# The window mask of a decoder's local attention moved from matmuls before the exponential to selections on GpSimd after it

## The chip, the cores and the metric

The kernel runs on one core of a Trainium2 chip. Its time is the device time of one execution in microseconds (us), lower is better. TensorE does the matmuls and transposes, ScalarE the activations, VectorE reductions and elementwise work, GpSimd (POOL in the rows) small elementwise work, SyncE issues the DMAs.

## The reference, cut to what matters

The whole computation is six layers on x of 16 x 256 x 256, a layer norm behind each. The change concerns the second, a local attention of 16 heads of 16 channels in which a query sees the keys at most 64 positions away:

```
scores = jnp.einsum('bhnqd,bhnkd->bhnqk', qb, kband) * math.sqrt(dk)
valid = (rel >= -W) & (rel <= W) & (kpos >= 0) & (kpos < s)        # W = 64
scores = jnp.where(valid[None, None], scores, neg)
attn = jax.nn.softmax(scores, axis=-1)
out = jnp.einsum('bhnqk,bhnkd->bhnqd', attn, vband)
```

## The kernel before

The program has four stages, one after the other on all engines. The first holds the first two layers and the router of the third, in a loop of 8 iterations (`PAIRS`) of two sequences of 256 tokens each. The second runs the third layer's experts (whose attention uses the same functions without a mask), the third the next two layers, the fourth the last mixture of experts.

**The local attention of one iteration** (`pe_attention`, `act_attention`, `dve_attention`) has 32 units (2 sequences x 16 heads) in 16 pairs `p` and 8 quads. Every score is computed twice. `scores(p)` computes queries x keys for the two heads of a pair: four mask matmuls (L177, `add_mask`, bf16, 384 columns: the mask added through an identity) and four score matmuls (L207), from which VectorE takes the negated row maximum (L395). Six pairs later (`LAG = 6`) `scores_t(p)` computes keys x queries: again four mask matmuls (L177), four that subtract the maximum (L230), four of the scores (L235). ScalarE takes the exponential of each head (L364) into `prob`, a ring of six heads, each with 2 tiles of 128 keys x 192 queries. `values(quad)` multiplies four heads of `prob` with the values and a column of ones (L253, 24 matmuls), so that the row sum comes out too; ScalarE copies the result out (L357, `keep_out`).

**The order of the work is written out by hand.** TensorE's step `i` is: `scores(i)` while `i < 16`; then with `t = i - 6`, `scores_t(t)`, which waits for the exponential of the first head of pair `t - 1`; then, at each even `t` from 2 on, `values(t // 2 - 1)`, which waits for the exponentials of both heads of pair `t - 1`; then at odd `i` the transposes of the maxima (L264) or of the output (L273, L428). `values(7)` comes behind the last step and is followed by the output projection (L682). ScalarE's order is the exponentials of a pair and, behind each second head of an even pair from the third on, `keep_out`, which waits for `values`:

```python
for n in range(UNITS):
    act.wait_ge(*a["scoresT"](it, n // 2 + 1))
    if n >= PROBS:
        act.wait_ge(*a["pv"](it, (n - PROBS) // 4 + 1))
    ...
    if n >= 5 and n % 4 == 1:
        keep_out(n // 4 - 1)
```

GpSimd has little to do in this stage: two reciprocal roots of 128x2 (L459) and one addition of 128x1024 (L934) ahead of the attention and one root of 128x4 behind it, in each iteration.

Of the kernel before, what the change touches and what calls it, by code (L numbers as in the profile page):

```python
# [9 lines left out]
ALU = mybir.AluOpType  # L10
# [3 lines left out]
P = 128  # L14
BATCH, SEQ, DIM = 16, 256, 256
# [15 lines left out]
BATCH_UNITS = 8  # L31
BATCHES = UNITS // BATCH_UNITS
LAG = 6
PROBS = 6
BLOCKS = HEADS // 2
HEAD_PAIRS = UNITS // 2
BATCH_PAIRS = BATCH_UNITS // 2
# [24 lines left out]
def build(nc, d, out):  # L62
    with ExitStack() as ctx:
# [94 lines left out]
        def rows_of(j):  # L158

            return slice(64 * j, 64 * j + 64)  # L160
# [10 lines left out]
        def pe_attention(pe, it, a, mask, win, project_out, early_out, stacking=True, beside=None, between=None):  # L171
            slot_of = lambda t: slice(t * SEQ, t * SEQ + win)

            def add_mask(bank, j, half):

                r, turned = rows_of(j), (j + half) % 2
                pe.matmul(PS[:, bank, :].rearrange("p (t k) -> p t k", t=2)[:, :, 0:win], identity_turned[r, turned, :],  # L177
                          mask[r, turned, :, :],
                          start=(half == 0), stop=False)
# [33 lines left out]
            def scores_t(p):  # L213

                s, g, slot = p // BLOCKS, p % BLOCKS, p // BATCH_PAIRS % 2
                if p >= 1:
                    pe.wait_ge(*a["exp"](it, 2 * p - 1))
                bank = [4 + (2 * p + j) % 3 for j in range(2)]
                if mask is not None:
                    for half in range(2):  # L220
                        for j in range(2):
                            add_mask(bank[j], j, half)
                for j in range(2):
                    r, n = rows_of(j), (2 * p + j) % BATCH_UNITS
                    if win == SEQ:
                        pe.matmul(PS[:, bank[j], :].rearrange("p (k q) -> p k q", k=2), pick_head[r, n, :],  # L226
                                  maxT[r, slot, :].unsqueeze(1).to_broadcast([64, 2, SEQ]), start=(mask is None), stop=False)
                    else:
                        for kt in range(2):
                            pe.matmul(PS[:, bank[j], slot_of(kt)], pick_head[r, n, :], maxT[r, slot, columns_of(win, kt)],  # L230
                                      start=(mask is None), stop=False)
                for kt in range(2):
                    for j in range(2):
                        queries = columns_of(win, kt)
                        last = pe.matmul(PS[:, bank[j], slot_of(kt)],  # L235
                                         stacked_k[rows_of(j), g, s * SEQ + kt * P:s * SEQ + (kt + 1) * P],
                                         stacked_q[rows_of(j), g, s * SEQ + queries.start:s * SEQ + queries.stop],
                                         start=False, stop=(kt == 1))
                last.then_inc(a["scoresT"].sem, 1)

            def values(quad):


                pe.wait_ge(*a["exp"](it, 4 * quad + 4))
                if quad >= 1:
                    pe.wait_ge(*a["pvout"](it, quad))
                first, both = SEQ - win, 2 * win - SEQ
                for kt, start, col, width in ((0, True, 0, win), (1, False, first, both), (1, True, win, first)):
                    for n in range(4 * quad, 4 * quad + 4):
                        s, h = n // HEADS, n % HEADS  # L250
                        if width:
                            skip = col - kt * first
                            last = pe.matmul(PS[32 * (h % 4):32 * (h % 4) + 32, 7, col:col + width], V1[:, 2 * s + kt, h, :],  # L253
                                             prob[:, n % PROBS, kt, skip:skip + width], start=start, stop=(kt == 1))
                last.then_inc(a["pv"].sem, 1)
# [200 lines left out]
        def pool_rstd(pool, it, var_ready, rstd_ready, k=1, tiles=TILES, first=0):  # L456
# [60 lines left out]
        logit_exp = sb1("logit_exp", [1, 2, 6])  # L517
        logit_sum = sb1("logit_sum", [1, 2])
        chosen_weight = sb1("chosen_weight", [1, 4])

        weights_loaded = signal("weights_loaded", 0)
        in1 = signal("in1", 48)
# [4 lines left out]
            "y2", "x1b", "x2", "x2turned", "x2T", "mean", "meanT",  # L527
            "logits", "top", "lexp", "chosen", "spread", "chosen_out")}
        att1 = attention_signals()
        stored1 = signal("stored1", 32, base=32)  # L530

        window_stage = big[:, 0:2, :].rearrange("p b f -> p (b f)")[:, 0:4 * WINDOW_KEYS]
# [394 lines left out]
        def pool_phase1(pool):  # L927
            pool.wait_ge(weights_loaded.sem, WEIGHTS1)
            pool.wait_ge(*consts_ready(0, 1))
            with pool.Fori(0, PAIRS) as it:  # L930
                for s in range(2):
                    pool_rstd(pool, it, one["var"], one["rstd"], s + 1, 2, 2 * s)
                pool.wait_ge(*one["x1"](it, 2))
                pool.tensor_tensor(xb[:, :, :], xn[:, :, :], wo_b[:, :].unsqueeze(1).to_broadcast([P, TILES, DIM]),  # L934
                                   ALU.add).then_inc(one["x1b"].sem, 1)
                pool_rstd(pool, it, one["var"], one["rstd"], 3)


# [907 lines left out]
        four = {n: signal(f"e_{n}", STEPS, base) for n, base in  # L1846
                (("gu", 0), ("silu", 0), ("hidden", 2), ("high", 0), ("low", 0), ("down", 0), ("added", 2))}
        four_ln = {n: three[n].after(PAIRS, 1) for n in ("var", "rstd")}
        four_ln["out"] = signal("z_out", 1)
        stored4 = stored3.after(PAIRS, 16)  # L1850
        group_slot = (xT, cT)

# [380 lines left out]
```

## Time and profile before

| what | value |
|---|---|
| median of 3 runs | 4582.36 us (4580.63 to 4583.11) |
| profiled execution, its own time | 4581.73 us |
| profiled execution, span from first to last instruction | 4579.9 us |
| mean granted TensorE clock | 0.87 of 2.4 GHz |
| TensorE busy | 3762.2 us, 82% of the span |
| VectorE busy | 2409.2 us, 53% |
| ScalarE busy | 1394.9 us, 30% |
| GpSimd busy | 721.6 us, 16% |
| first stage (8 iterations) | until about 1125 us |

Busy time overlaps between engines. The ends of matmuls are modelled, so that a group's time reads longer than the distance to the next group's start: for TensorE the distances between starts are the safer measure.

### The profile page before, as it was taken

The numbers are of one execution on the slowest core, as the hardware profiler recorded it, in microseconds if no ns is written. First come the engines' busy times: TensorE is split into PE (matmuls) and PEld (weight loads), VectorE is DVE, ScalarE is ACT, GpSimd is POOL, SyncE is SP. The second block draws the span as 40 slices with busy tenths as digits, with TensorE's granted clock in tenths as the row PEclk, the third lists the DMA queues.
The fourth block names the chain that finished last, engine by engine and source line by source line (L and its number), as shares of the span: only waits on it lengthen the run. The fifth ranks groups of instructions, "written<-read, shape, count | busy, mean of one in ns | idle before, by whom it ended". The sixth has DMA issues, their size and how long they took to land.

```text
span 4579.9 us, 66164 instructions
## 1 busy us (share of the span) xinstructions
PE 3762.2 (82%) x23936; PEld 2976.5 (65%) x23936; DVE 2409.2 (53%) x5229; ACT 1394.9 (30%) x2627; POOL 721.6 (16%) x598
## 2 busy tenths in 40 slices
PE   5777777776688988898898677777769999999995
PEld 3555555555466666666676555555558888888884
DVE  4545555553355555555556344444455555555556
ACT  1333332332334334334333122222223333333331
POOL 0000000000111111111111000000013333333332
PEclk8888888888799999998998766666679999999997
DMA  2000000001665766766665100101030000000001
GB/s 77 10 24 24 15 24 24 10 24 63 139 185 161 154 185 165 152 184 168 151 181 136 37 28 28 46 33 33 24 102 14 10 14 10 10 14 10 14 7 37
DMA packets 143668, 312.44 MB, mean 68 GB/s; under 512 B 19514, under 2 KB 65594, under 8 KB 135362
## 3 DMA queue, kind: packets, MB, share of 16 engines
q1 hardware_dynamic: 143554, 310.73, 24.9%
q8 instruction: 94, 1.54, 0.1%
q14 instruction: 20, 0.16, 0.0%
HBM read 247.22 MB, written 63.47 MB: 68 GB/s over the span
## 4 chain that ended last, share of the span: by engine, by line
issue 64%; PE 28%; POOL 5%; DVE 1%; DMA 1%; SPq 1%; ACT 0%; POOLq 0%; DVEq 0%; ACTq 0%
PE PS L1900 16%; PE PS L1911 8%; POOL rstd L459 1%; POOL k_low L1302 1%; POOL xb L1319 1%; POOL xb L1311 1%; POOL q_low L1302 1%; PE PS L1122 1%; PE PS L1133 1%; POOL hvar L1815 1%; POOL xb L934 0%; PE PS L253 0%; PE PS L226 0%; SPq L568 0%; DVE neg_max L395 0%
## 5 line engine op out<-in xcount | busy, mean ns | idle before, releaser
L395 DVE TENSOR_REDUCE neg_max<-PS 128x4 f32<-128x1024 f32 (+1 forms) x384 | 433.2, 1132 | 239.9 <-PE PS L207 237.1
L459 POOL TENSOR_TENSOR rstd<-var_eps,minus_half 128x2 f32<-128x2 f32 (+1 forms) x136 | 103.6, 762 | 2464.5 <-DVE var_eps L448 2464.5
L364 ACT ACTIVATE prob<-PS 128x512 f32<-128x512 f32 (+1 forms) x768 | 389.9, 560 | 305.1 <-PE PS L235 304.0
L1982 DVE SCALAR_TENSOR_TENSOR acc<-PS,route,acc 128x256 f32<-128x256 f32 x1088 | 451.2, 477 | 52.8 <-PE PS L1911 47.8
L2023 POOL TENSOR_TENSOR h_low<-hidden_t,h_high 128x512 fp32r<-128x512 f32 x272 | 351.9, 1294 | 736.6 <-ACT h_high L1948 736.6
L1900 PE MATMUL PS<-x_high,w_high 128*128 128x512 f32 x1088 | 427.8, 393 | 26.4 <-DVEq L2001 26.4
L1900 PE MATMUL PS<-x_low,w_high 128*128 128x512 f32 x1088 | 427.5, 393 | 0.0
L1900 PE MATMUL PS<-x_high,w_low 128*128 128x512 f32 x1088 | 424.1, 390 | 0.0
L1973 DVE TENSOR_TENSOR hidden_t<-silu_g,PS 128x512 f32<-128x512 f32 x272 | 187.2, 688 | 435.4 <-ACT silu_g L1946 435.4
L1946 ACT ACTIVATE silu_g<-PS 128x512 f32<-128x512 f32 x272 | 162.4, 597 | 554.6 <-PE PS L1900 554.6
L1911 PE MATMUL PS<-w_high,h_low 128*128 128x256 f32 x1088 | 307.9, 283 | 0.0
L1911 PE MATMUL PS<-w_low,h_high 128*128 128x256 f32 x1088 | 307.8, 283 | 0.0
L1911 PE MATMUL PS<-w_high,h_high 128*128 128x256 f32 x1088 | 306.5, 282 | 0.6 <-POOL h_low L2023 0.6
L207 PE MATMUL PS<-stacked_k,stacked_q 64*128 64x256 f32 (+1 forms) x1536 | 204.3, 351 | 81.7 <-DVE neg_max L395 47.5
L1122 PE MATMUL PS<-xnT,w_up 128*128 128x256 f32 x1024 | 229.6, 382 | 22.0 <-ACT xnT L435 22.0
L1900 PEld LDWEIGHTS PS<-x_high,w_high 128*128 128x128 f32 x1088 | 206.1, 189 | 62.3 <-issue 26.5
L207 PEld LDWEIGHTS PS<-stacked_k,stacked_q 64*128 64x128 f32 x1536 | 139.4, 212 | 155.8 <-issue 85.1
L1948 ACT ACTIVATE h_high<-hidden_t 128x512 fp32r<-128x512 f32 x272 | 172.0, 632 | 216.0 <-DVE hidden_t L1973 216.0
L1900 PEld LDWEIGHTS PS<-x_high,w_low 128*128 128x128 f32 x1088 | 205.0, 188 | 44.8
L1122 PEld LDWEIGHTS PS<-xnT,w_up 128*128 128x128 f32 x1024 | 191.9, 190 | 54.4 <-ACT xnT L435 29.6
L1900 PEld LDWEIGHTS PS<-x_low,w_high 128*128 128x128 f32 x1088 | 206.0, 189 | 32.5
L1133 PE MATMUL PS<-w_down,prob 128*128 128x256 f32 x1024 | 223.6, 379 | 0.0
(320 smaller groups left out, 6999.7 us busy)
## 6 DMA issues: line engine op xcount, KB each, us to landing
w_down<-in_f_down SPq DMA_DIRECT2D x32, 1408.0 KB, 9.5
w_up<-in_f_up SPq DMA_DIRECT2D x32, 1028.0 KB, 10.2
w_qkv<-in_f_qkv SPq DMA_DIRECT2D x32, 898.0 KB, 12.0
w_out<-in_f_out SPq DMA_DIRECT2D x32, 640.0 KB, 13.9
stacked_q<-scratch_q_high SPq DMA_DIRECT2D x64, 256.0 KB, 8.0
stacked_k<-scratch_k_high SPq DMA_DIRECT2D x64, 256.0 KB, 16.1
w_expert<-in_experts SPq DMA_DIRECT2D x34, 384.0 KB, 3.0
cT<-in_ctxT SPq DMA_DIRECT2D x16, 512.0 KB, 4.8
```

What stands on the lines that cost most here:

```text
L207: last = pe.matmul(PS[:, base + j, slot_of(qt)], stacked_q[rows_of(j), g, s * SEQ + qt * P:s * SEQ + (qt + 1) * P], stacked_k[rows_of(j), ...
L364: act.activation(prob[:, n % PROBS, :, 0:win], src, ACT.Exp, scale=scale).then_inc(a["exp"].sem, 1)
L395: dve.tensor_reduce(neg_max[:, h:h + 2, :].rearrange("p h q -> p (h q)"), src, AX.X, ALU.max, negate=True).then_inc(a["max"].sem, 1)
L1122: last = pe.matmul(PS[:, 4 * e + blk // 2, (blk % 2) * SEQ:(blk % 2 + 1) * SEQ], w_up[:, e, ki * DFF + blk * P:ki * DFF + (blk + 1) * P], ...
L1133: last = pe.matmul(PS[:, DOWN_BANK[e], tt * DIM:(tt + 1) * DIM], hidden2(e, ki)[:, tokens(tt)], w_down[:, e, ki * DIM:(ki + 1) * DIM], sta ...
L1900: last = pe.matmul(PS[:, 2 * (n % 2) + m, :], w[:, j, col:col + INNER], x_half[:, ki, g * TOK:(g + 1) * TOK], start=(ki == 0 and k == 0), ...
L1911: last = pe.matmul(PS[:, 4 + 2 * (n % 2) + t // 2, (t % 2) * DIM:(t % 2 + 1) * DIM], h_half[:, n % SLOTS, tokens(t)], w[:, j, 2 * KT * INN ...
L1946: act.activation(silu_g[:, n % 2, :], PS[:, 2 * (n % 2), :], ACT.Silu).then_inc(four["silu"].sem, 1)
L1948: act.activation(h_high[:, n % SLOTS, :], hidden_t[:, n % 2, :], ACT.Copy).then_inc(four["high"].sem, 1)
L1973: dve.tensor_tensor(hidden_t[:, n % 2, :], silu_g[:, n % 2, :], PS[:, 2 * (n % 2) + 1, :], ALU.mult)\
L1982: last = dve.scalar_tensor_tensor(out=acc[:, tile, :], in0=PS[:, 4 + 2 * (n % 2) + t // 2, (t % 2) * DIM:(t % 2 + 1) * DIM], scalar=route4 ...
L2023: pool.tensor_tensor(h_low[:, n % SLOTS, :], hidden_t[:, n % 2, :], h_high[:, n % SLOTS, :].bitcast(F32), ALU.subtract).then_inc(four["low ...
```

## The change

It touches only the first stage's attention, the ring that the attentions share, and one semaphore's use.

1. In `scores_t` the four mask matmuls of a pair are left out. The matmuls that subtract the maximum now open the accumulation, and for the window they are issued by tile of keys (head 0, head 1, then the scores of both, then the next tile) and no more head by head. `scores` keeps its mask, so the maximum is still that of the keys within reach.
2. For each quad GpSimd waits for its four exponentials, does an addition of 128x1 (`near_started`), waits for that, sets the probabilities of keys too far on one side to zero (`affine_select` over 4 heads x 2 tiles x 192 queries, 1536 elements in each partition, in place), waits for that, and does the same for the other side. The second selection raises the new signal `near`.
3. `values` waits for `near` of its quad in place of the exponentials where there is a mask.
4. `PROBS` goes from 6 to 8 (the buffer has eight heads already).
5. The last stage's `out` signal takes over the semaphore of another, to make room for `near`.

```diff
@@ -31,7 +31,7 @@
 BATCH_UNITS = 8
 BATCHES = UNITS // BATCH_UNITS
 LAG = 6
-PROBS = 6
+PROBS = 8
 BLOCKS = HEADS // 2
 HEAD_PAIRS = UNITS // 2
 BATCH_PAIRS = BATCH_UNITS // 2
@@ -216,32 +216,37 @@
                 if p >= 1:
                     pe.wait_ge(*a["exp"](it, 2 * p - 1))
                 bank = [4 + (2 * p + j) % 3 for j in range(2)]
-                if mask is not None:
-                    for half in range(2):
+                def subtract_max(j, kts):
+                    r, n = rows_of(j), (2 * p + j) % BATCH_UNITS
+                    if len(kts) == 2:
+                        pe.matmul(PS[:, bank[j], :].rearrange("p (k q) -> p k q", k=2), pick_head[r, n, :],
+                                  maxT[r, slot, :].unsqueeze(1).to_broadcast([64, 2, SEQ]), start=True, stop=False)
+                    else:
+                        pe.matmul(PS[:, bank[j], slot_of(kts[0])], pick_head[r, n, :],
+                                  maxT[r, slot, columns_of(win, kts[0])], start=True, stop=False)
+
+                if win == SEQ:
+                    for j in range(2):
+                        subtract_max(j, (0, 1))
+                for kt in range(2):
+                    if win != SEQ:
                         for j in range(2):
-                            add_mask(bank[j], j, half)
-                for j in range(2):
-                    r, n = rows_of(j), (2 * p + j) % BATCH_UNITS
-                    if win == SEQ:
-                        pe.matmul(PS[:, bank[j], :].rearrange("p (k q) -> p k q", k=2), pick_head[r, n, :],
-                                  maxT[r, slot, :].unsqueeze(1).to_broadcast([64, 2, SEQ]), start=(mask is None), stop=False)
-                    else:
-                        for kt in range(2):
-                            pe.matmul(PS[:, bank[j], slot_of(kt)], pick_head[r, n, :], maxT[r, slot, columns_of(win, kt)],
-                                      start=(mask is None), stop=False)
-                for kt in range(2):
+                            subtract_max(j, (kt,))
                     for j in range(2):
                         queries = columns_of(win, kt)
                         last = pe.matmul(PS[:, bank[j], slot_of(kt)],
                                          stacked_k[rows_of(j), g, s * SEQ + kt * P:s * SEQ + (kt + 1) * P],
                                          stacked_q[rows_of(j), g, s * SEQ + queries.start:s * SEQ + queries.stop],
-                                         start=False, stop=(kt == 1))
+                                         start=False, stop=(win != SEQ or kt == 1))
                 last.then_inc(a["scoresT"].sem, 1)
 
             def values(quad):
 
 
-                pe.wait_ge(*a["exp"](it, 4 * quad + 4))
+                if mask is None:
+                    pe.wait_ge(*a["exp"](it, 4 * quad + 4))
+                else:
+                    pe.wait_ge(*a["near"](it, quad + 1))
                 if quad >= 1:
                     pe.wait_ge(*a["pvout"](it, quad))
                 first, both = SEQ - win, 2 * win - SEQ
@@ -517,6 +522,7 @@
         logit_exp = sb1("logit_exp", [1, 2, 6])
         logit_sum = sb1("logit_sum", [1, 2])
         chosen_weight = sb1("chosen_weight", [1, 4])
+        near_started = sb1("near_started", [P, 1])
 
         weights_loaded = signal("weights_loaded", 0)
         in1 = signal("in1", 48)
@@ -527,6 +533,7 @@
             "y2", "x1b", "x2", "x2turned", "x2T", "mean", "meanT",
             "logits", "top", "lexp", "chosen", "spread", "chosen_out")}
         att1 = attention_signals()
+        att1["near"] = signal("att_near", QUADS)
         stored1 = signal("stored1", 32, base=32)
 
         window_stage = big[:, 0:2, :].rearrange("p b f -> p (b f)")[:, 0:4 * WINDOW_KEYS]
@@ -927,12 +934,24 @@
         def pool_phase1(pool):
             pool.wait_ge(weights_loaded.sem, WEIGHTS1)
             pool.wait_ge(*consts_ready(0, 1))
+            nothing = pool.to_reg(0.0)
             with pool.Fori(0, PAIRS) as it:
+                restart(pool, pool_chain)
                 for s in range(2):
                     pool_rstd(pool, it, one["var"], one["rstd"], s + 1, 2, 2 * s)
                 pool.wait_ge(*one["x1"](it, 2))
                 pool.tensor_tensor(xb[:, :, :], xn[:, :, :], wo_b[:, :].unsqueeze(1).to_broadcast([P, TILES, DIM]),
                                    ALU.add).then_inc(one["x1b"].sem, 1)
+                for quad in range(QUADS):
+                    pool.wait_ge(*att1["exp"](it, 4 * quad + 4))
+                    near = prob[:, 4 * (quad % 2):4 * (quad % 2) + 4, :, 0:WINDOW_KEYS]
+                    link(pool, pool_chain, pool.tensor_tensor(near_started[:, :], minus_half[:, 0:1], minus_half[:, 0:1], ALU.add))
+                    link(pool, pool_chain, pool.affine_select(
+                        near, near, [[0, 4], [WINDOW, 2], [-1, WINDOW_KEYS]], ALU.is_ge, nothing, base=WINDOW,
+                        channel_multiplier=1))
+                    pool.affine_select(
+                        near, near, [[0, 4], [-WINDOW, 2], [1, WINDOW_KEYS]], ALU.is_ge, nothing, base=WINDOW,
+                        channel_multiplier=-1).then_inc(att1["near"].sem, 1)
                 pool_rstd(pool, it, one["var"], one["rstd"], 3)
 
 
@@ -1846,7 +1865,7 @@
         four = {n: signal(f"e_{n}", STEPS, base) for n, base in
                 (("gu", 0), ("silu", 0), ("hidden", 2), ("high", 0), ("low", 0), ("down", 0), ("added", 2))}
         four_ln = {n: three[n].after(PAIRS, 1) for n in ("var", "rstd")}
-        four_ln["out"] = signal("z_out", 1)
+        four_ln["out"] = one["top"].after(PAIRS, 1)
         stored4 = stored3.after(PAIRS, 16)
         group_slot = (xT, cT)
```

## Rows read from the trace of the kernel before

**Rows 1.** The page, parts 1 and 2: busy time, and busy tenths in 40 slices
```profile
PE 3762.2 (82%) x23936; PEld 2976.5 (65%) x23936; DVE 2409.2 (53%) x5229; ACT 1394.9 (30%) x2627; POOL 721.6 (16%) x598
...
POOL 0000000000111111111111000000013333333332
```

**Rows 2.** Windows: start:end, length, busy us (instructions), granted clock, DMA share, GB/s
```profile
1.00:1105.00 1104.00, 805.15 (x6550) 605.50 (x6551) 563.96 (x1068) 354.68 (x623) 38.11 (x31) 0.87 0.07 24
382.00:384.00 2.00, 2.00 (x14) 1.70 (x15) 0.86 (x1) 0.00 (x0) 0.00 (x0) 0.50 0.00 0
393.50:422.70 29.20, 27.43 (x460) 21.74 (x460) 12.93 (x21) 16.76 (x40) 0.00 (x0) 1.00 0.01 2
422.70:432.00 9.30, 7.44 (x53) 5.98 (x54) 1.05 (x2) 0.98 (x2) 0.00 (x0) 0.86 0.00 0
```

**Rows 3.** Timeline of TensorE, third iteration: start us, us, operation, count, idle before
```profile
393.56 0.50 PE L177 MATMUL PS<-window_mask,identity_turned 64*128 64x384 bf16 x4
...
401.52 0.86 PE L253 MATMUL PS<-prob,V 128*32 128x192 f32 x24
402.31 0.50 PE L177 MATMUL PS<-window_mask,identity_turned 64*128 64x384 bf16 x4
...
402.86 0.50 PE L177 MATMUL PS<-window_mask,identity_turned 64*128 64x384 bf16 x4
403.06 0.50 PE L230 MATMUL PS<-maxT,pick_head 64*128 64x192 f32 x4
403.39 0.39 PE L235 MATMUL PS<-stacked_q,stacked_k 64*128 64x192 f32 x4
403.62 0.50 PE L177 MATMUL PS<-window_mask,identity_turned 64*128 64x384 bf16 x4
...
404.37 0.50 PE L177 MATMUL PS<-window_mask,identity_turned 64*128 64x384 bf16 x4
...
405.22 0.86 PE L253 MATMUL PS<-prob,V 128*32 128x192 f32 x24
...
422.65 0.86 PE L253 MATMUL PS<-prob,V 128*32 128x192 f32 x24 [1.04 <-ACT prob L364]
```

**Rows 4.** Timeline of ScalarE, the same stretch
```profile
402.45 0.38 ACT L357 ACTIVATE qT<-PS 128x256 f32<-128x256 f32 x1
403.82 0.87 ACT L364 ACTIVATE prob<-PS 128x384 f32<-128x384 f32 x2 [0.99 <-PE PS L235]
405.33 0.87 ACT L364 ACTIVATE prob<-PS 128x384 f32<-128x384 f32 x2 [0.64 <-PE PS L235]
```

**Rows 5.** Groups of GpSimd by line and shape, whole span: count, busy us, mean ns
```profile
L2023 POOL TENSOR_TENSOR h_low<-hidden_t,h_high 128x512 fp32r<-128x512 f32 x272 | 351.9, 1294 | 736.6 <-ACT h_high L1948 736.6
L459 POOL TENSOR_TENSOR rstd<-var_eps,minus_half 128x2 f32<-128x2 f32 x112 | 79.4, 709 | 1712.8 <-DVE var_eps L448 1712.8
...
L459 POOL TENSOR_TENSOR rstd<-var_eps,minus_half 128x4 f32<-128x4 f32 x24 | 24.2, 1010 | 751.8 <-DVE var_eps L448 751.8
L934 POOL TENSOR_TENSOR xb<-xn,wo_b 128x1024 f32<-128x1024 f32 x8 | 18.8, 2346 | 6.8 <-DVE xn L452 6.8
```

**Rows 6.** Timeline of all engines, last stage, at a handover from ScalarE to GpSimd
```profile
3599.90 0.63 ACT L1948 ACTIVATE h_high<-hidden_t 128x512 fp32r<-128x512 f32 x1 [0.75 <-DVE hidden_t L1973]
...
3600.61 1.29 POOL L2023 TENSOR_TENSOR h_low<-hidden_t,h_high 128x512 fp32r<-128x512 f32 x1 [2.73 <-ACT h_high L1948]
```

**Rows 7.** Timeline of all engines, first stage, at a handover from GpSimd to VectorE
```profile
365.55 0.83 POOL L459 TENSOR_TENSOR rstd<-var_eps,minus_half 128x2 f32<-128x2 f32 x1 [1.20 <-DVE var_eps L448]
...
366.42 0.73 DVE L452 TENSOR_SCALAR xn<-rr,mv,rstd 128x256 f32<-128x256 f32 x2 [0.27 <-POOL rstd L459]
```

**Rows 8.** Timeline of TensorE at the start of the third iteration's attention
```profile
381.91 0.82 PE L177 MATMUL PS<-window_mask,identity_turned 64*128 64x384 bf16 x4 [1.42 <-DVE stacked_k L390]
382.25 0.85 PE L207 MATMUL PS<-stacked_k,stacked_q 64*128 64x192 f32 x4
382.88 0.70 PE L191 MATMUL PS<-q_high,stack_q 64*128 64x512 f32 x2
```

## The prediction, made before the changed kernel ran

> **What bounds the kernel now.** I read the page first [rows 1]: TensorE is the busiest engine, and GpSimd does almost nothing in the first stage, the one that changes. The windows [rows 2] then tell where in an iteration the change lies: in the attention of the third one, 393.50 to 422.70, TensorE's granted clock is 1.00, its full level of 2.4 GHz, ScalarE is busy 16.76 us of 29.20 and GpSimd 0.00. So the idle engine has room in sum; what counts is whether its new work lies in a chain. For that I read the two timelines [rows 3, 4] against the order written in the code.
>
> TensorE's steps follow each other closely. By the starts, `values` takes 402.31 - 401.52 = 0.79 us, `scores` 402.86 - 402.31 = 0.55, `scores_t` 403.62 - 402.86 = 0.76, of which the four masks are 403.06 - 402.86 = 0.20. ScalarE begins the exponentials 0.96 us after `scores_t` begins (402.86 to 403.82, again 404.37 to 405.33), so 0.20 behind its end, and needs 0.87 for both heads of a pair. The next `scores_t` begins 0.55 us after the pair's exponentials did (403.82 to 404.37), as it waits for the first head alone [rows 3, 4]. The stretch from the first `scores_t` to `values(7)` is 422.65 - 393.56 = 29.09 us, and its quads are 405.22 - 401.52 = 3.70 us apart in the middle [rows 3]. TensorE and the handovers to ScalarE share that time; nothing else bounds it.
>
> **The change, part by part.**
>
> *Masks out, new order in `scores_t`.* The masks are 0.20 us a pair. The four maximum matmuls take 0.33 (403.06 to 403.39), head by head, and the four score matmuls 0.23 (to 403.62), alternating between the heads [rows 3]. Issued alternately, both kinds may take 0.23, so `scores_t` comes to between 2 x 0.23 = 0.46 and 0.56. I take 0.50. Were nothing else changed, this would shorten TensorE's work by 16 x 0.26 = 4.2 us an iteration at most.
>
> *The selections: where they lie.* `values(q)` stands in TensorE's order ahead of `scores(i+1)` and `scores_t(t+1)`, and `near` of the next quad needs the exponentials of exactly that `scores_t(t+1)`. While GpSimd works on quad q, ScalarE can do one pair (`t`) and then stands in `keep_out`, which waits for `values(q)`. So nothing of quad q+1's second pair can be done beside quad q's selections: they are in series with TensorE and ScalarE, once a quad. The ring of eight doesn't loosen this. The ring's own wait was already met, since `keep_out` at head 5 waits for the same `values(0)` for which heads 6 to 9 do, and head 10 asks for what `keep_out` at head 9 has waited for. I cost the ring at nothing in all three stages' attentions, and the renamed semaphore too.
>
> Behind GpSimd's wait only its last root of the iteration is queued, which is needed after the attention. SyncE's loads wait for `xb` and the values, both ahead of it.
>
> *One quad after the change.* Call X the time from the fourth exponential's end to the start of `values`. From there to the next quad's fourth exponential: `values` 0.79, `scores` 0.55, `scores_t` 0.50, handover 0.20, two exponentials 0.87, together 2.91 us. From quad 4 on there is no `scores` left, which gives 2.36. The transposes at odd steps lie beside ScalarE's exponentials and GpSimd's selections. The first leg, from the first `scores_t` to the fourth exponential, is 0.50 + 0.20 + 0.55 + 0.50 + 0.20 + 0.87 = 2.82. The stretch becomes 2.82 + 4 x 2.91 + 3 x 2.36 + 8X = 21.54 + 8X, against 29.09 before: **8X - 7.55 us** more in each iteration. It pays only if X is under 0.94 us.
>
> *What X is.* ScalarE to GpSimd is 3600.61 - 3600.53 = 0.08 us [rows 6], and GpSimd to VectorE 0.04 [rows 7]; I take 0.10 to TensorE and 0.10 for each of GpSimd's two waits on itself, which no row shows. GpSimd's two-input operations cost 1294 ns for 512 elements and 2346 for 1024 [rows 5]: 2.05 ns an element and 0.24 us fixed. The small addition is thus 0.25. X = 0.08 + 0.25 + 3 x 0.10 + 2S = 0.63 + 2S, with S one selection of 1536 elements.
>
> *What S is, is the open question*; the trace holds no selection. From below: it reads one tensor and not two, and at half the two-input rate, 1.03 ns an element, S = 0.24 + 1.58 = 1.82. From above: it also compares an index over three nested dimensions, and that could cost as much as the second input or more. At 2.05 ns S = 3.40, at one and a half times that 4.97. The rows also show that GpSimd's price depends strongly on the operation: the root goes from 709 to 1010 ns for two more elements [rows 5]. I take the middle of half and full rate, 1.54 ns an element: S = 2.61, X = 5.85, and 8 x 5.85 - 7.55 = 39.3 us an iteration, **314 us** in eight.
>
> A rule of the Trainium skill bears on it. The GPSIMD Engine Reference, in its section on performance pitfalls for Q7 kernels, gives a loop that compares and selects 2.03 cycles an element, and 1.03 if unrolled by two, with a 1.2 GHz clock in its specifications. As an estimate from that page, S would be 2.84 or 1.56 us and the 314 us would be 343 or 180. No row here shows it.
>
> *The clock.* TensorE would now wait some 5 us in a period of 8 to 9. In the windows its clock is 0.50 (1.2 GHz) in 382 to 384, behind a stretch in which it mostly waited [rows 2], and `scores` then takes 382.88 - 381.91 = 0.97 instead of 0.55 [rows 8], a factor of 1.76. With all of `values`, `scores` and `scores_t` at the lower level, four quads lose 1.40 us each and three 0.98, together 8.5, and the projection behind (the window from 422.70 on has 0.86 [rows 2]) some 2 more. Bounds are thus 0 and 10.5 us an iteration; the waits are long, so I take two thirds, 7 us, **56 us** in eight.
>
> *Sum.* 314 + 56 = 370 us more. The profiled execution has 4581.7 us (its span of 4579.9 and 1.8 around it), 0.6 below the median shown, so the median becomes 4582.4 + 370, about **4952 us**.
>
> **The rivals.**
>
> 1. *The selections are light* (S under 1.8 us). For it: one input, whole rows without gaps inside a head's tile. Against: every GpSimd row here has a software-like price. With S = 1.5, X = 3.63 and 21.5 us an iteration without loss of clock: 4754 us. Chance 0.17.
> 2. *The selections are heavy* (S over 3.4 us). For it: the roots' price [rows 5]. At S = 4.97, X = 10.57, 77.0 us an iteration, and with all the clock's loss 84 more: 4582 + 616 + 84 = 5282 us. At twice the two-input rate (S = 6.55) it would be 5480 or so. Chance 0.23.
> 3. *Not slower.* The mechanism would be that GpSimd's work ends before TensorE gets to `values`. In `scores_t(t)` TensorE begins at the first head's exponential, and the second ends 0.32 us later, so `scores_t` hides only about 0.2 us of X. At X = 0.63, the selections free, the sum is 8 x 0.63 - 7.55 = -2.5 us an iteration: 4562 us. This decides once X is under 0.94, S under 0.16 us, while 512 elements with two inputs cost 1.29 us [rows 5]. Chance 0.02, with another 0.01 for no change.
> 4. *The forecast*, S between 1.8 and 3.4 us: 4795 (the lower, no loss of clock) to 5081 us (the upper, 415 + 84). Chance 0.57.
>
> **How the numbers follow.** The predicted time is the forecast's, 4950. The range 4750 to 5280 takes in the forecast (0.57), nearly all of the light rival (0.13 of 0.17) and over half of the heavy one (0.14 of 0.23). Its two ends are S = 1.5 without and S = 5.0 with the clock's loss. All but rival 3 are slower: slower 0.97, same 0.01, faster 0.02, where 0.2% (9 us) is about what a measurement of this kernel can tell from no change.
>
> **What would show each step.** The starts of `values` in an iteration should be about 8 to 10 us apart, all alike, where they were 3.70, with an idle time ahead of each that GpSimd ended. ScalarE should show a pair of exponentials at once behind the other's four and then wait in `keep_out`. `scores_t` should take 0.46 to 0.56 us where the clock is full. GpSimd should have three instructions a quad, 64 of each selection kind or 128 in one group; its mean says at once which rival holds, and the stretch should be 21.54 + 8X. The granted clock inside it should be below 1.00. The stages behind should have kept their lengths. The forecast is wrong if the selections have another price than 2.6 us, by 128 us for each us of S; the direction only if they cost almost nothing, or if something of the order that I read as serial is not.

## The result, and the profile after

| | median us | runs |
|---|---|---|
| before | 4582.73 | 4580.63 to 4585.53 |
| changed | 4828.44 | 4810.52 to 4832.26 |

The changed kernel is slower: ratio 1.0528, 95% interval 1.05 to 1.0556, 246 us. The profiled execution took 4810.5 us, the shortest of the four, with a span of 4808.3. From the end of the first stage on, the span is as it was: the last iteration's `L713` matmul starts at 1352.89 us and the one before the change (`L706`) at 1125.45, a difference of 227.4 of the spans' 228.4.

The page, parts 1 and 2, after, beside [rows 1]:

```profile
PE 3825.5 (80%) x23424; PEld 3021.4 (63%) x23424; DVE 2409.4 (50%) x5229; ACT 1397.7 (29%) x2627; POOL 929.2 (19%) x790
...
POOL 0221122112211111111111000000003333333332
```

TensorE's busy time rises by 63 us although it has 512 fewer matmuls, and GpSimd is now busy in the first stage. The groups of GpSimd by shape tell what the new work costs, the number that no row of before had:

```profile
L949 POOL TENSOR_SCALAR_AFFINE_SELECT prob<-prob 128x1536 f32<-128x1536 f32 x64 | 97.7, 1526 | 4.7
L952 POOL TENSOR_SCALAR_AFFINE_SELECT prob<-prob 128x1536 f32<-128x1536 f32 x64 | 97.6, 1525 | 4.4
...
L948 POOL TENSOR_TENSOR near_started<-minus_half 128x1 f32<-128x1 f32 x64 | 12.3, 193 | 431.7 <-ACT prob L369 431.7
```

A selection takes 1.53 us, not 2.61. GpSimd's waits stand ahead of the small addition and not ahead of the selections. Two windows of the third iteration follow, beside [rows 2]. The first is the stretch from the first `scores_t` to `values(7)`, the second the part behind it, up to the next iteration's first `scores_t`:

```profile
449.18:507.14 57.96, 34.57 (x390) 26.64 (x387) 12.93 (x21) 17.04 (x40) 25.95 (x24) 0.70 0.00 0
507.14:613.01 105.87, 73.97 (x376) 54.65 (x378) 57.77 (x114) 27.92 (x39) 4.90 (x4) 0.82 0.07 25
```

The part behind it in the kernel before:

```profile
422.65:530.07 107.42, 74.30 (x376) 54.81 (x377) 57.80 (x114) 27.92 (x39) 4.89 (x4) 0.83 0.08 25
```

The stretch has grown from 29.09 [rows 3] to 57.96 us, and its granted clock fell from 1.00 to 0.70. Over all eight iterations the stretches are 232 us before and 462 us after, and the seven parts between them 751 and 747 us, so that the whole loss lies in the stretches. TensorE's timeline, of which the matching rows are [rows 3]:

```profile
449.18 0.28 PE L225 MATMUL PS<-maxT,pick_head 64*128 64x192 f32 x2
...
449.63 0.51 PE L177 MATMUL PS<-window_mask,identity_turned 64*128 64x384 bf16 x4
...
450.37 0.36 PE L225 MATMUL PS<-maxT,pick_head 64*128 64x192 f32 x2
...
450.91 0.50 PE L177 MATMUL PS<-window_mask,identity_turned 64*128 64x384 bf16 x4
...
455.50 1.51 PE L258 MATMUL PS<-prob,V 128*32 128x192 f32 x24 [3.16 <-POOL prob L952]
...
463.43 1.51 PE L258 MATMUL PS<-prob,V 128*32 128x192 f32 x24 [2.79 <-POOL prob L952]
...
471.35 1.51 PE L258 MATMUL PS<-prob,V 128*32 128x192 f32 x24 [2.54 <-POOL prob L952]
...
487.13 1.51 PE L258 MATMUL PS<-prob,V 128*32 128x192 f32 x24 [3.16 <-POOL prob L952]
...
494.17 0.86 PE L258 MATMUL PS<-prob,V 128*32 128x192 f32 x24 [1.01 <-POOL prob L952]
...
500.09 1.51 PE L258 MATMUL PS<-prob,V 128*32 128x192 f32 x24 [3.16 <-POOL prob L952]
```

The quads are 7.93 us apart (455.50 to 463.43 to 471.35) where they were 4.08 and 3.70 in turn, and after the last `scores` 7.04 (487.13 to 494.17) or 5.92 (494.17 to 500.09). At the full clock `scores_t` without masks takes 449.63 - 449.18 = 0.45 us where it follows without a gap, and 450.91 - 450.37 = 0.54 us behind one. ScalarE, beside [rows 4], does one pair (452.38) behind the quad's fourth exponential, then stands until `values` is done and copies it out (457.08):

```profile
451.11 0.87 ACT L369 ACTIVATE prob<-PS 128x384 f32<-128x384 f32 x2 [0.41 <-PE PS L237]
452.38 0.87 ACT L369 ACTIVATE prob<-PS 128x384 f32<-128x384 f32 x2 [0.41 <-PE PS L237]
457.08 0.38 ACT L362 ACTIVATE qT<-PS 128x256 f32<-128x256 f32 x1 [3.82 <-PE PS L258]
459.03 0.87 ACT L369 ACTIVATE prob<-PS 128x384 f32<-128x384 f32 x2 [1.57 <-PE PS L237]
```

The chain of waits of one quad, in order of time (start, length, what):

```profile
451.49 0.49 ACT prob L369
451.99 0.07 issue
452.06 0.20 POOL near_started L948
...
452.32 1.53 POOL prob L949
...
453.93 1.53 POOL prob L952
...
455.50 1.51 PE PS L258 x24
```

From the fourth exponential's end (451.98) to the start of `values` (455.50) it is 3.52 us, the X of the prediction: the addition and the two selections one behind the other, with nothing else between the exponential and `values`.

### The profile page after: what moved, and what is told of

Same layout as the page of the kernel before. It is cut to its first block, busy times and chain, and to the rows that moved or that the text cites. A ratio compares the mean times of both kernels' runs of the same rounds, so it can differ in the third digit from the quotient of the medians.

```text
span 4808.3 us, 65358 instructions
## 1 busy us (share of the span) xinstructions
PE 3825.5 (80%) x23424; PEld 3021.4 (63%) x23424; DVE 2409.4 (50%) x5229; ACT 1397.7 (29%) x2627; POOL 929.2 (19%) x790
## 4 chain that ended last, share of the span: by engine, by line
issue 41%; PE 40%; POOL 9%; DVE 7%; ACT 2%; DMA 1%; SPq 0%; POOLq 0%; ACTq 0%; DVEq 0%
PE PS L1919 16%; PE PS L1930 8%; PE PS L258 2%; POOL prob L952 2%; POOL prob L949 2%; PE PS L594 1%; POOL rstd L464 1%; PE PS L177 1%; PE PS L655 1%; PE PS L664 1%; PE PS L682 1%; ACT prob L369 1%; PE PS L433 1%; POOL k_low L1321 1%; PE PS L689 1%
## 5 line engine op out<-in xcount | busy, mean ns | idle before, releaser
L258 PE MATMUL PS<-prob,V 128*32 128x256 f32 (+3 forms) x3584 | 236.8, 403 | 179.1 <-POOL prob L952 179.1
L207 PE MATMUL PS<-stacked_k,stacked_q 64*128 64x256 f32 (+1 forms) x1536 | 220.7, 374 | 83.5 <-DVE neg_max L400 47.6
L258 PEld LDWEIGHTS PS<-prob,V 128*32 128x32 f32 x3584 | 115.5, 131 | 254.3 <-POOL prob L952 191.7
L207 PEld LDWEIGHTS PS<-stacked_k,stacked_q 64*128 64x128 f32 x1536 | 154.2, 231 | 162.9 <-issue 94.1
```

The lines of the kernel that those rows point to most:

```text
L207: last = pe.matmul(PS[:, base + j, slot_of(qt)], stacked_q[rows_of(j), g, s * SEQ + qt * P:s * SEQ + (qt + 1) * P], stacked_k[rows_of(j), ...
```

## The experiments

**The dose: no selection, and one.** Both keep the order and the wait, and both leave keys out of reach in the result.

```diff
-link(pool, pool_chain, pool.tensor_tensor(near_started...))
-link(pool, pool_chain, pool.affine_select(near, ...))       # one side
-pool.affine_select(near, ...).then_inc(near)                # other side
+pool.tensor_tensor(near_started...).then_inc(near)          # e1: none
+# e2: near_started (linked), then the second selection alone
```

> Leaves out both selections (so the probabilities out of reach are not set to zero); the small addition alone raises the signal. Series theory: X falls from 3.52 to about 0.35 us (0.08 + 0.19 + handover), the stretch from first scores_t to values(7) becomes 21.54 + 8 x 0.35 = 24.3 us against 29.09 before, so the time is about 4545 us, some 38 below before, and the granted clock of the stretch is 1.00 again. Rival (the loss is that of the new order of TensorE's matmuls or of the clock, not of the selections): it stays above 4650.

> Leaves out the first selection of each quad (keys too far on one side stay in). Series theory: X = 0.08 + 0.19 + 0.07 + 1.53 + 0.08 = 1.95 us, the stretch 21.54 + 8 x 1.95 = 37.1 us without loss of clock, 8 more than before, and up to 4 more with it: 4647 to 4680 us, about half way between the run without selections and the changed kernel. Rival (part of the selections is hidden, only the second one shows): as the changed kernel within 30 us or, the other way, as before within 20 us.

Measured: 4557.28 us without (ratio 0.9941, 95% interval 0.9925 to 0.9958) and 4683.71 with one (1.0222, 1.0205 to 1.0239). Windows of the stretch, first without selections:

```profile
386.40:411.79 25.39, 23.41 (x391) 18.52 (x387) 12.66 (x21) 16.81 (x40) 1.55 (x8) 1.00 0.00 0
```

and with one:

```profile
415.80:456.88 41.08, 28.80 (x391) 22.32 (x387) 12.84 (x21) 17.04 (x40) 13.75 (x16) 0.81 0.00 0
```

So 25.4, 41.1 and 58.0 us with none, one and two, and 126 and 145 us in the time for each step. 64 selections of 1.53 us with a wait of 0.07 us each are 102 us; the rest comes together with a lower clock, which goes 1.00, 0.81, 0.70. The stretch grows by 15.7 and 16.9 us with the first and the second. The selections and nothing else of the change make the loss. The run without them gained 25 us, not 38, as its stretch came to 25.4 us where 24.3 were expected and the part behind it to 107.76 where the kernel before has 107.42. The one with a single selection came out 4 us above its range.

**What the masks and the order are worth.** One run takes the masks out of `scores_t` and does nothing on GpSimd, so that keys out of reach stay in; one is the kernel before with the new order, the ring of eight and the masks; one puts the masks back into the changed kernel.

```diff
 # e4, on the changed kernel
-for quad in range(QUADS): ... affine_select ...              # GpSimd
-pe.wait_ge(*a["near"](it, quad + 1))
+pe.wait_ge(*a["exp"](it, 4 * quad + 4))
 # e3, on the changed kernel, and e9, on e4 (start and stop flags to match: left out here)
+for half in range(2):
+    for j in range(2):
+        add_mask(bank[j], j, half)
```

> The masks out of scores_t and the new order of its matmuls, but no GpSimd work at all and values waiting for the exponentials as before (leaves out the restriction to the window in the probabilities). My sum's bound for the masks' worth: at most 16 x 0.26 = 4.2 us an iteration, 4549 us, and close to the run without selections. Rival (the stretch before is bound by VectorE's maxima or ScalarE, and TensorE's masks were covered): 4582 within 9 us.

> The kernel before with the ring of eight and the new order of scores_t's matmuls (by tile of keys, the heads in turn), but with the masks kept and without GpSimd. My sum put the order at 0.10 us a pair and the masks at 0.20 with up to 0.26 together. With 0.10 the stretch loses 1.6 us, 13 us in all: 4566 to 4572 us. Rival (the ring or the order is worth nothing, and the masks are the whole gain of the run with the masks out alone): 4580 within 5 us. Rival the other way (the order is the whole of it): 4535 to 4545 us.

> The changed kernel with the four mask matmuls of each pair put back into scores_t; the selections stay and find zeros. Series theory: scores_t lies in the chain once a quad and twice in the first leg, so 9 x 0.26 = 2.3 us an iteration at the full clock and 4.1 at the lower, 19 to 33 us in all: 4847 to 4861 us. Rival (the masks now lie beside GpSimd's wait and their removal bought nothing): 4828 within 8 us.

Measured: masks out alone 4533.55 us (0.9894, 0.9876 to 0.9913), 15 us below what its expectation gave as the most; order and ring alone 4582.94 (1.0, 0.9991 to 1.0009), the first rival's value and not the 4566 to 4572 expected; masks back in the changed kernel 4827.12 (1.0532, 1.0514 to 1.055), outside its 4847 to 4861 and inside the rival's range. The order with its masks, TensorE's timeline of one pair:

```profile
396.12 0.50 PE L177 MATMUL PS<-window_mask,identity_turned 64*128 64x384 bf16 x4
396.32 0.39 PE L225 MATMUL PS<-maxT,pick_head 64*128 64x192 f32 x2
396.54 0.27 PE L241 MATMUL PS<-stacked_q,stacked_k 64*128 64x192 f32 x2
...
396.88 0.50 PE L177 MATMUL PS<-window_mask,identity_turned 64*128 64x384 bf16 x4
```

396.12 to 396.88 is 0.76 us, as before [rows 3]. With the masks in place the order and the ring give nothing. Taking the masks out of that version is the whole gain: the quads are 3.57 and 3.15 us apart where they were 4.08 and 3.69, 0.25 to 0.27 a pair. That is more than the 0.20 of the masks by themselves; whether the old order would give as much without masks, no run shows. The windows of the stretch without masks and of what follows:

```profile
378.75:403.77 25.02, 23.23 (x391) 18.51 (x387) 12.66 (x21) 16.67 (x40) 0.00 (x0) 1.00 0.00 0
403.77:508.44 104.67, 73.31 (x376) 54.15 (x378) 57.81 (x114) 27.92 (x39) 4.89 (x4) 0.84 0.07 25
```

4.07 us of the stretch make 32 to 33 us in eight. The rest comes from the part behind it, whose code is the same but which takes 104.67 us here, 107.42 before and 107.76 in the run without selections, with clocks of 0.84, 0.83 and 0.81. In the two profiled executions, 52 us apart, it is 32 us in the eight stretches and 18 in the seven parts behind them. In the changed kernel the same masks are worth nothing: putting them back gives 4827 against 4828. Its windows and two `values` show why:

```profile
451.59:509.44 57.85, 36.00 (x450) 27.66 (x446) 13.02 (x21) 17.14 (x40) 25.99 (x24) 0.78 0.00 1
```

```profile
473.28 1.44 PE L262 MATMUL PS<-prob,V 128*32 128x192 f32 x24 [2.52 <-POOL prob L956]
...
481.58 0.86 PE L262 MATMUL PS<-prob,V 128*32 128x192 f32 x24 [2.56 <-POOL prob L956]
...
488.28 1.51 PE L262 MATMUL PS<-prob,V 128*32 128x192 f32 x24 [2.93 <-POOL prob L956]
```

Quads at the full clock are 6.70 us apart (481.58 to 488.28), which is 2.91 + 3.52 + 0.26; others are 8.30. The masks add their 0.26, the clock is 0.78 instead of 0.70 over the stretch, and it again takes 57.9 us. In the other iterations it takes 54.8 to 60.9 us, and the eight together 461 us against 462. So the rival's number came true by another way than the rival's: the masks do lie in the chain, and a higher clock gives back what they cost.

**The clock by itself.**

```diff
+pe.wait_ge(*a["exp"](it, 4 * quad + 4))
+for k in range(12):
+    pe.matmul(PS[:, 4 + (4 * quad + 6) % 3, 0:2 * win], identity_turned[0:64, 0, :], mask..., start=True, stop=True)
 pe.wait_ge(*a["near"](it, quad + 1))
```

> The changed kernel with twelve extra mask matmuls (bf16, 384 columns) for each quad on TensorE, between the fourth exponential and the wait for GpSimd, into a bank that nobody reads before it is written anew. They do no useful work. Clock theory: quads of the changed kernel are 7.9 us apart at the lower level and 2.91 + 3.52 = 6.4 at the full one; with TensorE kept busy in its waits the level stays at 1.00 more of the time, the stretch goes from 57.9 towards 21.54 + 8 x 3.52 = 49.7 us, up to 8 x 8.2 = 66 us less: 4762 to 4800 us. Rival (the waits themselves are all of the loss and the clock follows without a price, or the extra matmuls delay values): 4828 or more.

Measured 4773.40 us (1.0419, 1.0402 to 1.0437): 55 us less than the changed kernel, for 768 matmuls more (51 us if each is set against the runs of before beside it). The window of its stretch:

```profile
440.92:491.38 50.46, 41.07 (x487) 28.35 (x483) 12.65 (x21) 17.04 (x40) 25.95 (x24) 0.96 0.00 1
```

```profile
453.62 0.86 PE L262 MATMUL PS<-prob,V 128*32 128x192 f32 x24 [0.77 <-POOL prob L956]
...
456.68 2.12 PE L251 MATMUL PS<-window_mask,identity_turned 64*128 64x384 bf16 x12
460.00 0.86 PE L262 MATMUL PS<-prob,V 128*32 128x192 f32 x24 [1.20 <-POOL prob L956]
```

The clock is 0.96, the quads are 6.38 us apart (453.62 to 460.00), and the stretch takes 50.5 us, where 21.54 + 8 x 3.52 is 49.7. So near the full clock the prediction's formula holds within 1 us, and 7 to 8 us of the 58.0 are the clock's. The other iterations take 50.5 to 52.9 us, at clocks from 0.96 down to 0.88. Part of the gain goes again behind the stretch: in the two profiled executions, 34 us apart, the stretches are 52 us shorter and the parts behind them 17 us longer.

**The place of GpSimd's work.** By pair instead of by quad; then `values` one step later with whole quads, and with it `keep_out`.

```diff
 # e6
-for quad in range(QUADS):  ... 4 heads a selection
+for pair in range(2 * QUADS):  ... 2 heads a selection
 # e7
-if t >= 2 and t % 2 == 0: values(t // 2 - 1)
+if t >= 3 and t % 2: values((t - 3) // 2)      # behind scores_t and the transposes
-if n >= 5 and n % 4 == 1: keep_out(n // 4 - 1)
+if n >= 7 and n % 4 == 3: keep_out(n // 4 - 1)
+pe.wait_ge(*a["maxT"]...)                     # where transposes stand just ahead of values
```

> The changed kernel with the selections by pair of heads instead of by quad: twice as many of 768 elements. The first pair of a quad is then handled while TensorE and ScalarE make the second. Series theory: only the second pair's part lies in the chain, X = 0.08 + 0.19 + 2 x 0.86 + 3 x 0.07 = 2.2 us, the stretch 21.54 + 8 x 2.2 = 39.1 us and up to 8.5 more for the clock, 10.2 to 18.7 us an iteration above before: 4664 to 4732 us. Rival (GpSimd's total work is what bounds, not its place in the chain): not below the changed kernel's 4828, as the small additions double.

> The changed kernel with the same selections of whole quads, but values(q) one step later in TensorE's order (behind scores_t(2q+3) instead of scores_t(2q+2)) and ScalarE's keep_out behind the next pair's exponentials. The next quad's exponentials are then made beside GpSimd's selections. Series theory: quads fall from 7.9 to about 3.8 us (the wait w and the period T solve T = 1.07 - w + 3.52 and w = T - 3.0; GpSimd alone needs 3.4), the stretch to 30.4 to 33 us: 4594 to 4614 us, most of the loss gone with the same work on every engine. Rival (the work of GpSimd is the loss, wherever it lies): above 4780.

Measured: by pair 4727.20 us (1.0318, 1.0301 to 1.0335), inside its range, although GpSimd did more instructions. Late values 4639.40 us (1.013, 1.0113 to 1.0146). The window of its stretch:

```profile
406.33:441.09 34.76, 25.42 (x390) 19.89 (x386) 12.93 (x21) 17.18 (x40) 25.83 (x24) 0.91 0.00 0
```

GpSimd is as busy in the stretch, 25.83 us against 25.95, and the stretch takes 34.8 us instead of 58.0. With the same work on every engine the loss is 61 us beside the run's own before, where it was 246: 185 us are gone. It was the place in the order. It missed its range by 25 us. The first four quads are 3.83 us apart in the mean, as expected (3.8), and the next three 5.28, 4.50 and 3.35. In the longest, `values` is followed by the transposes of the output (L278), at a low clock:

```profile
427.96 1.19 PE L258 MATMUL PS<-prob,V 128*32 128x192 f32 x24 [1.17 <-POOL prob L958]
429.08 1.97 PE L278 MATMUL PS<-identity,qT 128*128 128x128 f32 x8
...
430.98 0.53 PE L225 MATMUL PS<-maxT,pick_head 64*128 64x192 f32 x2
```

```profile
427.96:433.24 5.28, 4.69 (x49) 3.85 (x49) 1.05 (x2) 1.26 (x3) 3.16 (x3) 0.68 0.00 0
```

**Less work for GpSimd.** Each selection can only hit 128 of a tile's 192 queries. All four versions keep `values` late. `e8` selects those 128 by pair; `e10` by quad, with the transposes of the maxima ahead of `scores` and their copy on VectorE ahead of the next maximum; `e11` is `e10` with quads 0 and 7 on TensorE's masks again; `e12` has quads 0, 2, 4 and 7 on masks and the others by pair.

```diff
-near = prob[:, 4 * (quad % 2):..., :, 0:WINDOW_KEYS]; affine_select(near, ..., base=WINDOW, channel_multiplier=1)
+late_keys = prob[:, 4 * (quad % 2):..., :, WINDOW:WINDOW + P]; affine_select(late_keys, ..., base=0, channel_multiplier=1)
+early_keys = prob[:, 4 * (quad % 2):..., :, 0:P]; affine_select(early_keys, ..., base=WINDOW, channel_multiplier=-1)
```

> As the run with late values, and the selections by pair and only over the 128 queries of each tile that each of them can reach (512 elements instead of 1536 a quad and side's half). GpSimd then needs 0.19 + 2 x 0.64 + 3 x 0.07 = 1.7 us a pair, less than a pair's 1.6 to 1.8 on TensorE, and its wait is covered except behind the last quad. Series theory: quads of 3.2 to 3.4 us as in the run with the masks out alone, the stretch 25.0 + 1.7 to 28 us, 4547 to 4570 us: below before and the changed kernel. Rival (GpSimd, now at 3.4 us a quad, becomes the bound): 4595 or more.

> Late values and selections over 128 queries a tile, by quad (1024 elements, two of 1.08 us), and the transposes of the maxima moved ahead of scores in their step, their copy on VectorE ahead of the next maximum, so that values doesn't wait for that copy as it did in the run before (quads of 4.1 us). Series theory: X = 0.08 + 0.19 + 2 x 1.08 + 3 x 0.07 = 2.65, quads (1.07 + 3.0 + 2.65) / 2 = 3.36 us and 2.9 behind the last scores, the stretch 2.82 + 2.65 + 4 x 3.36 + 3 x 2.9 = 27.6 us against 28.9 before: 4565 to 4585 us, level with or a little below before. Rival (what is left of the loss is GpSimd's or the last quad's uncovered selection at the full 2.65 us and more waits of TensorE): 4600 or more.

> As the run with late values, small selections by quad and the transposes in front, but quads 0 and 7 take the masks on TensorE again and only quads 1 to 6 the selections. What no order can cover, GpSimd's time behind the last quad, is then gone, and so is that behind the first. Series theory: the last interval falls from 3.28 to about 2.8 us and the first leg by 0.4, the masks of four pairs cost 1.0 in part: stretch 28.3 to 29.2 us against 29.7, 4580 to 4596 us. Rival (the middle quads are not bound by the wait but by GpSimd's work, so that less of it speeds up all of them): below 4570.

> Quads 0, 2, 4 and 7 with the masks on TensorE, quads 1, 3, 5 and 6 with selections by pair over 128 queries a tile, late values, transposes in front. GpSimd has 1.7 us a pair in only half of the quads, so that its wait should be covered by the other half's work; TensorE saves 8 x 0.26 = 2.1 us an iteration. If the wait for GpSimd is what kept the last versions from a gain, the stretch comes to about 27 us, 4568 us, below before by 10 to 15. Rival (the later place of values itself costs what the masks give back): 4580 or more.

Measured: `e8` 4598.27 us (1.0038, 1.0025 to 1.005), `e10` 4600.00 (1.0033, 1.0021 to 1.0046), `e11` 4558.94 (0.9946, 0.9933 to 0.996), `e12` 4558.48 (0.9948, 0.9935 to 0.9962). The groups of the selections in `e8`, `e6` and `e10`, for 512, 768 and 1024 elements:

```profile
L955 POOL TENSOR_SCALAR_AFFINE_SELECT prob<-prob 128x512 f32<-128x512 f32 x128 | 81.9, 639 | 9.4
L949 POOL TENSOR_SCALAR_AFFINE_SELECT prob<-prob 128x768 f32<-128x768 f32 x128 | 108.9, 851 | 9.4
L959 POOL TENSOR_SCALAR_AFFINE_SELECT prob<-prob 128x1024 f32<-128x1024 f32 x64 | 70.3, 1099 | 4.7
```

All four missed: the first two came out above their ranges (4547 to 4570 and 4565 to 4585), `e11` below its 4580 to 4596, and `e12` about 10 us below its 4568. In `e8` the rival was right that GpSimd was now a bound. In its stretch GpSimd waited only 2.0 us in three waits besides the long one ahead of the attention (waiter, releaser, us in total, times, longest):

```profile
POOL near_started L954 <- ACT prob L373: 27.8, 4, 25.8
```

Its `values` also waited 1.5 us, in three waits, for VectorE's copy of the maxima. In `e10` it is TensorE that waits for GpSimd, 4.6 us in five waits, 2.4 of them behind the last quad. Windows of the stretch and of the part behind it, for `e10`:

```profile
397.74:427.45 29.71, 23.54 (x391) 18.41 (x387) 13.12 (x22) 17.13 (x40) 19.12 (x24) 0.99 0.00 0
427.45:536.65 109.20, 77.34 (x376) 56.85 (x378) 57.44 (x114) 27.92 (x39) 4.88 (x4) 0.80 0.07 24
```

and for `e11`:

```profile
386.33:414.08 27.75, 24.35 (x406) 19.22 (x402) 13.27 (x22) 17.02 (x40) 14.34 (x18) 1.00 0.00 0
414.08:518.93 104.85, 72.75 (x376) 53.78 (x376) 57.46 (x114) 27.92 (x39) 4.89 (x4) 0.84 0.07 25
...
678.96:785.46 106.50, 74.93 (x376) 55.70 (x377) 57.47 (x114) 27.92 (x39) 4.89 (x4) 0.82 0.07 25
```

`e11` won 2.0 us in this stretch and 4.4 behind it; over all iterations 16 us in the stretches and 23 behind them. The middle quads are no faster (3.07 to 3.74 us against 3.15 to 3.71); the last interval is, 1.36 us instead of 3.28, since TensorE no longer waits there for GpSimd. The part behind has a clock of 0.84 in one iteration and 0.82 in another, where `e10` has 0.80 and 0.81. So neither its theory nor its rival foresaw the larger half.

`e11` and `e12` beat both kernels, by 24 and 25 us against the one before. `e12`'s stretch is 27.3 us, as expected. But against the kernel before only 10 and 14 us lie in their stretches; 14 and 11 lie in the parts behind, where the clock differs and where, from `e10` on, the first transposes of the maxima and their copy come in another order. Which of the two gives the gain there isn't shown; `e10`, with the same order, has none.

## Why the prediction was right, point by point, and where not

- **Serial order: right.** GpSimd's two selections, `values`, `scores_t` and the exponentials follow each other once a quad, as the chain shows, and moving `values` one step, with the same work, took 185 of the 246 us away.
- **21.54 + 8X: right** at the full clock: 50.5 us measured with the filler against 49.7. The first leg was 455.50 - 449.18 = 6.32 us, against 2.82 + 3.52 = 6.34, and the one later quad at the full clock 5.92 against 2.36 + 3.52 = 5.88.
- **Quads 8 to 10 us apart, all alike: missed.** They were 7.93 us apart at first and 7.04 or 5.92 later. The prediction's own sum has two lengths, with `scores` and without, and X was 3.52 instead of 5.85.
- **X apart from S:** 0.63 was taken, 3.52 - 2 x 1.53 = 0.46 measured. The addition took 0.19 and the handovers 0.04 to 0.08. That is 0.17 us too much in each quad, 11 us in all.
- **S: mis-sized.** The step that failed is the middle between half and full two-input rate, 2.61 us. 1.08 us too much, 16 times in each of 8 iterations, is 138 us, more than the whole distance of 124 us from 4952 to 4828; the clock's 5 us too little and the 18 us by which the median lies above the profiled execution go the other way. Four sizes were measured, 0.64 us for 512 elements, 0.85 for 768, 1.10 for 1024 and 1.53 for 1536, which makes 0.865 ns an element and 0.20 us fixed. The slope is below even the lower bound of 1.03: half the price of an operation with two inputs was still too high for this one with one input. The page that the prediction cited, the GPSIMD Engine Reference of the Trainium skill, gives 1.03 cycles an element for the unrolled compare and select loop; the measured slope is 1.04 cycles of 1.2 GHz, so the trace agrees with that one of its two figures. Whether the selection runs such a loop no run here shows.
- **The clock: right in kind, a little small.** 7 us an iteration were taken, of a bound of 8.5 in the stretch and 2 behind. Inside the stretch it was 57.96 - 49.7 = 8.3, nearly all of the bound; behind it the part got 1.55 us shorter instead of 2 longer (105.87 against 107.42). Over all eight iterations the two come to 65 us more and 3 us less, 61 where 56 were taken. The rival that the clock follows without a price fell with the filler run.
- **The masks' worth: right in sum, wrong in its parts.** `scores_t` took 0.45 or 0.54 us (0.46 to 0.56 predicted), 0.25 to 0.27 a pair less than with masks, but the order gives nothing by itself. And the term counted in the changed kernel's chain isn't there in the end: with the masks back the time is the same, at a higher clock.
- **Ring and semaphore at nothing: right**, the run with the order, the ring and the renamed semaphore has a ratio of 1.0.
- **The light rival** (S under 1.8 us, chance 0.17) is thus what happened as to S. That the time of 4828 lies in the forecast's own stretch of 4795 to 5081 is in part luck: its lower end stands for S = 1.82 without a loss of clock, and the time came out there with S = 1.53 and a loss of clock, which the light rival's 4754 didn't count. With the measured terms the sum is (8 x 3.52 - 7.55) x 8 + 61 = 226 us, 4809, within 2 us of the profiled execution.

Open is why three of the four executions took 14 to 22 us longer than the profiled one. Their mean granted clock was 0.841 where the profiled one had 0.844, but they have no trace, so that it isn't known where in the program they lost the time. The part behind the stretch, which was short in the profiled execution (105.9 us in five of seven iterations), takes 108 to 110 us in `e3`.

## What to carry to other kernels

Before work moves to an idle engine, look at where in the hand-written order its result is waited for: here TensorE's masks cost 0.25 us a pair, and the selections that replaced them 3.5 us a quad in series, while the same selections one step of the order later lost only a quarter as much. Cover such work with the next unit's, cut it to the elements that it can change, and leave the last unit, which nothing can cover, with the old method; all three together turned a 5% loss into a 0.5% gain, of which about half lies in the stretch that was changed. Leaving the masks out and selecting nowhere gained 1.1%, so that there was little to win here. And count a long wait of TensorE twice, once for itself and once for the clock behind it.

## What the runs showed of the hardware that I had not expected

- GpSimd's selection with one input runs at 0.865 ns an element and 0.20 us fixed, where its operations with two inputs take 2.05 ns an element [rows 5].
- Twelve useless matmuls in each wait of TensorE made the kernel 55 us faster; the clock of the stretch went from 0.70 to 0.96 (0.88 to 0.96 over the iterations). The Trainium skill's page TensorE: Matmul & The Clock Gate says in its Part 1 that the throttled state is the default and activity releases it; these runs agree.
- The part of an iteration behind the stretch, with the same code, took from 104.7 us (`e4`) to 110.0 us (one iteration of `e3`), with a clock of 0.84 and 0.80; within the one execution of `e11` it took 104.5 and 106.5 us. The mean clock alone doesn't give the time: it was 107.42 us at 0.83 before and 105.87 at 0.82 in the changed kernel. A saving in one stage can so come out a half larger (49 us for the 32 of the masks) or smaller (25 us for the 29 that a stretch of 25.4 us gives) in the time.
